# A token's number carried as a 129th column, batch 1's dispatch in a bank of its own, and the row copies moved to VectorE

## The chip, the cores and the metric

The kernel runs on one core of one Trainium2 chip. The time is the device time of one execution in microseconds (us). A core has a tensor engine (PE, with its weight loads shown apart as PEld), VectorE (DVE), ScalarE (ACT), GpSimd (POOL), and SyncE (SP), whose queue here issues most of the DMAs. Each engine takes its instructions strictly in program order; engines wait for each other through semaphores.

## What is computed

One decoder layer over 2 batches of 512 tokens of width 128: differential self-attention, cross-attention over 154 context rows, and a mixture of experts, each followed by a residual sum and a layer norm. The part that the change touches is the mixture of experts:

```python
probs = softmax(xf @ Wr + br)
topw, topi = top_k(probs, 2); topw = topw / sum(topw)
# per expert e:
h = gelu(xf @ Wi_e + bi_e) * sigmoid(xf @ Wg_e + bg_e)      # width 512
r = xf + (h @ Wo_e + bo_e)
y_e = (r - mean(r)) * rsqrt(var(r) + EPS) * g_e + b_e
out = sum over the two chosen experts of weight * y_e
```

There are 8 experts, and each token goes to two of them, so a batch has 1,024 token-expert pairs.

## The kernel before

Attention and cross-attention fill the first 313 us. The expert stage then works on tiles of 128 slots. A batch's 1,024 pairs are sorted by expert into 15 tiles (`GT`), each with rows of one expert only; 30 tiles in all (`TILES`), batch 0 first.

**Dispatch of a batch.** PE turns the normalised rows `x2` (`turn_x2`, L1709) and makes the router's logits (`logits`, L1715). DVE takes them (`take_logits`, L1204), ACT the exponentials, DVE picks the two experts (`pick_first`, `pick_second`), PE counts places (`prefix`, L1734), and DVE makes each pair's slot number (`take_slots`, L1242) and the table of tiles and experts (`map_tiles`, L1261). POOL scatters the x rows into the `slots` buffer in DRAM with 8 indirect DMAs (`scatter`, L907), and SP loads them back as tiles (`load_rows`, L553). A second set of 8 indirect DMAs (`own`, L912) writes each pair's number into `owners`, which SP loads into `owner` (`load_owners`, L561): it tells where a tile's result rows go. Batch 0's dispatch lies in the cross-attention, batch 1's beside the tiles of batch 0.

**A tile n.** PE transposes the 128 rows (`turn_rows_of`, L1849, two tiles ahead), ACT copies them from PSUM to `rows_T` (`copy_rows_T`, L760), PE multiplies with the expert's two weight matrices (`up`, L1861, 16 matmuls), ACT makes gelu and tanh (`activations`, L767), DVE the product (`gated`, L1275), PE the way down (`down`, L1879, 8 matmuls, two tiles later), DVE the statistics and the scaled row (`take_down`, L1283, result `z`), and POOL scatters `z` to `results` (`store_result`, L918). The expert's weights (512 KB a tile) come in through SP into a ring of four (`load_weights`, L579): the load of tile n is issued when `up` of tile n-4 is done.

**Order.** The loops are written out by hand. PE's loop n (L1926) is `up(n)`, side work, `turn_rows_of(n+2)`, `down(n-2)`; DVE's (L1383) is `gated(n)`, side work, `take_down(n-2)`; side work is batch 1's dispatch (tiles 2 to 8), products with `beta` (four steps a batch), and from loop 24 on batch 0's end: roots, `combine`, statistics, normalise. Batch 1's side products share PSUM bank 2 with the transposed rows, so PE waits in `side_work` (L1831) for ACT's copy and in `side_taken` (L1818) for the reader of the side product before it transposes on. SP's loop puts `load_owners(1)` after the load of tile 19 (`OWNER_LOAD`), `load_rows(1)` after that of tile 15, `load_results(0)` after that of tile 22.

Of the kernel before, what the change touches and what calls it, by code (L numbers as in the profile page):

```python
# [29 lines left out]
P = 128  # L30
# [124 lines left out]
def decoder_layer(nc, A, out):  # L155
    ctx = ExitStack()
    with ctx:
# [18 lines left out]
        columns = sb("columns", [P, 2 * P + NE + 2])  # L176
# [4 lines left out]
        row_id = cut(columns, 2 * P + NE + 1, 1)  # L181

# [20 lines left out]
        x2_both = sb("x2_both", [P, 2 * T])  # L203
# [3 lines left out]
        x2 = cut(x2_both, 0, NT, D)  # L207
        x2T = cut(x2_both, 1024, T)
# [29 lines left out]
        row_ids = sb("row_ids", [P, 2 * QT + GT], I32)  # L238
# [16 lines left out]
        late_rows = sb("late_rows", [P, GT, D])  # L255
# [3 lines left out]
        sb("probs_end", [P, 10240 - 4 * 2 * F - GT * D - NB * 2 * QT * ZW - QT * P - Z_RING * ZW])  # L259
# [22 lines left out]
        sb("w_end", [P, (2 * NE - W_RING) * 2 * F])  # L282
# [3 lines left out]
        first_rows = sb("first_rows", [P, GT, D])  # L286
# [27 lines left out]
        def rest_values(b):  # L314
# [3 lines left out]
        alone_homes = [x2_both[:, :], k_late[:, :]]  # L318
# [7 lines left out]
        slots = [nc.dram_tensor(f"slots{b}", [GT * P, D], F32, kind="Internal").ap() for b in range(NB)]  # L326
        owners = [nc.dram_tensor(f"owners{b}", [GT * P, 1], I32, kind="Internal").ap() for b in range(NB)]
# [19 lines left out]
            "rest_ready", "z_ready", "gatesT_ready", "gatesT_copied", "beta_ready", "beta_added", "bias_split", "ids_loaded", "owners_filled",  # L347
# [8 lines left out]
        owned = [sem(f"owned{b}") for b in range(NB)]  # L356
        owner_loaded = [sem(f"owner_loaded{b}") for b in range(NB)]
# [88 lines left out]
        def _(sp):  # L446
# [58 lines left out]
            for i in BODIES:  # L505
# [15 lines left out]
                if i == 3:  # L521
                    sp.dma_start(row_ids[:, :], A["row_ids"]).then_inc(S["ids_loaded"], 16)
                    sp.wait_ge(S["ids_loaded"], 16)
                    for b in range(NB):
                        sp.dma_start(owners[b].rearrange("(p t) o -> p (t o)", p=P),
                                     row_ids[:, 2 * QT:2 * QT + GT]).then_inc(S["owners_filled"], 16)
                if i in (4, 6):
                    sp.dma_start(slots[i // 2 - 2].rearrange("(t p) d -> p t d", p=P),
                                 x1[:, 2:3, :].broadcast_to([P, GT, D])).then_inc(S["slots_zeroed"], 16)
# [31 lines left out]
            def load_owners(b):  # L561

                sp.wait_ge(owned[b], 16 * 2 * QT)
                sp.dma_start(owner[:, b, :], owners[b].rearrange("(t p) o -> p (t o)", p=P),
                             allow_slow_non_contiguous=True).then_inc(owner_loaded[b], 16)

# [26 lines left out]
            load_owners(0)  # L593
            for n in range(W_RING, TILES):
# [5 lines left out]
                if n == OWNER_LOAD:  # L600
                    load_owners(1)
# [12 lines left out]
        def _(act):  # L614
# [195 lines left out]
        def _(pool):  # L810
# [96 lines left out]
            def scatter(b, t):  # L907

                for k in range(2):
                    nc.gpsimd.indirect_dma_start(slots[b], slot_index(b, t, k), x2[:, b * QT + t, :], None).then_inc(scattered[b], 16)  # L910

            def own(b, t):  # L912

                for k in range(2):
                    nc.gpsimd.indirect_dma_start(owners[b], slot_index(b, t, k),
                                                 row_ids[:, QT * k + t:QT * k + t + 1], None).then_inc(owned[b], 16)

            def store_result(n):  # L918
# [3 lines left out]
                pool.wait_ge(owner_loaded[b], 16)  # L922
# [7 lines left out]
            for t in range(QT):  # L930
                scatter(0, t)
# [1053 lines left out]
```

## Time and profile before

| | us |
|---|---|
| median of 3 runs | 455.93 (452.99 to 456.46) |
| the profiled execution, its own time | 457.72 |
| its span | 455.9 |
| expert stage: first `up` to last `z` | 313 to 438.4 |
| PE, DVE, ACT, POOL busy | 396.8, 289.1, 224.9, 137.5 |

The span is the time from the first to the last instruction that the profiler recorded; the execution's own time is 1.8 us more. A PE that is busy is not a PE at its peak, since matmuls overlap. PEclk is the clock granted to the tensor engine, 1.00 being 2.4 GHz and 0.50 being 1.2 GHz.

### The profile page before, as it was taken

Reading aid. Unit: us, or ns where it says so; the run is one execution under the profiler, and the core shown is the slowest. Engines: PE = TensorE matmul, PEld = TensorE weight load, DVE = VectorE, ACT = ScalarE, POOL = GpSimd, SP = SyncE. Lnnn points to the kernel's source line nnn. Section 1 sums busy time; section 2 is a strip of 40 time slices with the busy share of each in tenths; the row PEclk is TensorE's granted clock in tenths of the full one; section 3 lists DMA queues with packets and bytes.
Section 4 is the critical chain, followed back from the end, with each engine's and each line's share of the span. In section 5 each row is a group of like instructions: output and inputs, shape, how many; then the busy total and the mean of one; then the engine's idle time right before and its main releaser. Section 6 shows DMA issues by size and latency. Waiting matters only on the chain.

```text
span 455.9 us, 9687 instructions
## 1 busy us (share of the span) xinstructions
PE 396.8 (87%) x3635; PEld 320.9 (70%) x3656; DVE 289.1 (63%) x748; ACT 224.9 (49%) x561; POOL 137.5 (30%) x202
## 2 busy tenths in 40 slices
PE   6788999999999999999999899997869999499820
PEld 3465666666666668666999667996868989399710
DVE  7579888878888786644864246313467546237936
ACT  3632775665666667356000352205566767258500
POOL 8100424464456252000000000624034765213230
PEclk9799999999999999999999999999889999779955
DMA  5773253221101000100000006730444795646020
GB/s 154 221 229 83 56 124 114 71 83 32 26 27 46 5 3 1 59 1 1 1 0 1 1 0 164 236 105 2 142 149 136 228 188 83 203 141 195 14 77 23
DMA packets 42638, 39.08 MB, mean 86 GB/s; under 512 B 10978, under 2 KB 37711, under 8 KB 42592
## 3 DMA queue, kind: packets, MB, share of 16 engines
q1 hardware_dynamic: 40048, 35.92, 28.2%
q0 software_dynamic: 1984, 2.13, 1.5%
q8 instruction: 30, 0.49, 0.5%
q10 hardware_dynamic: 560, 0.40, 0.4%
q14 instruction: 16, 0.13, 0.1%
HBM read 29.48 MB, written 9.75 MB: 86 GB/s over the span
## 4 chain that ended last, share of the span: by engine, by line
PE 68%; DVE 17%; ACT 8%; issue 5%; DMA 2%; SPq 0%; POOLq 0%; DVEq 0%; ACTq 0%
PE bank L1549 8%; DVE neg_max L1079 8%; PE duo L1501 6%; PE bank L1797 5%; PE bank L1534 5%; PE duo L1875 5%; PE duo L1797 4%; PE bank L1894 4%; PE duo L1705 3%; PE bank L1875 3%; PE duo L1505 2%; PE duo L1651 2%; PE bank L1466 2%; ACT gate L783 2%; PE duo L1603 2%
## 5 line engine op out<-in xcount | busy, mean ns | idle before, releaser
L703 ACT ACTIVATE probs<-bank 128x512 f32<-128x512 f32 x160 | 87.7, 600 | 47.6 <-PE bank L1534 46.7
L1079 DVE TENSOR_REDUCE neg_max<-duo 128x2 f32<-128x1024 f32 (+2 forms) x96 | 96.6, 1036 | 12.7 <-PE duo L1505 12.6
L890 POOL TENSOR_SCALAR_AFFINE_SELECT probs<-probs 128x512 f32<-128x512 f32 x64 | 40.4, 635 | 98.7 <-ACT probs L703 98.6
L923 POOL DMA_INDIRECT results<-z,owner x30 | 31.6, 1055 | 73.9 <-DVE z L1295 59.5
L910 POOL DMA_INDIRECT slots<-x_both,slots_i x16 | 15.8, 986 | 105.2 <-DVE slots_i L1259 100.6
L1280 DVE SCALAR_TENSOR_TENSOR hidden<-gate,gelu 128x512 f32<-128x512 f32 x30 | 20.7, 691 | 36.6 <-PE bank L1894 23.4
L1549 PE MATMUL bank<-probs,v_now 128*32 128x128 f32 (+2 forms) x896 | 41.3, 322 | 0.0
L1875 PE MATMUL duo<-rows_T,w_ring 128*128 128x128 f32 x240 | 33.3, 298 | 7.7 <-issue 6.6
L1875 PEld LDWEIGHTS duo<-rows_T,w_ring 128*128 128x128 f32 x240 | 31.7, 213 | 8.1 <-issue 6.8
L1175 DVE TENSOR_REDUCE xneg<-duo 128x3 f32<-128x462 f32 (+1 forms) x48 | 27.0, 582 | 14.7 <-PE duo L1653 14.4
L1894 PE MATMUL bank<-wo_all,hidden 128*128 x240 | 34.8, 292 | 0.0
L720 ACT COPY wkv<-bank 128x512 f32<-128x512 f32 x16 | 8.6, 589 | 48.8 <-PE bank L1697 48.8
L1549 PEld LDWEIGHTS bank<-probs,v_now 128*32 128x32 f32 x896 | 23.8, 109 | 12.2 <-issue 6.2
L1894 PEld LDWEIGHTS bank<-wo_all,hidden 128*128 128x128 f32 x240 | 31.7, 206 | 0.9
L1875 PE MATMUL bank<-rows_T,w_ring 128*128 128x128 f32 x240 | 30.2, 280 | 0.0
L1797 PE MATMUL bank<-early,probs 128*128 128x65 f32 (+2 forms) x208 | 30.0, 284 | 0.0
L1505 PE MATMUL duo<-maskb,identb 128*128 128x128 bf16 (+2 forms) x176 | 29.8, 243 | 0.0
L1875 PEld LDWEIGHTS bank<-rows_T,w_ring 128*128 128x128 f32 x240 | 29.0, 198 | 0.0
L777 ACT ACTIVATE gelu<-duo,bias_cols 128x128 f32<-128x128 f32 x60 | 17.1, 368 | 22.2 <-PE duo L1875 21.0
L1797 PEld LDWEIGHTS bank<-early,probs 128*128 128x128 f32 x208 | 27.2, 191 | 0.5
L1501 PE MATMUL duo<-x_both,stacks 128*128 128x128 bf16 (+3 forms) x120 | 23.8, 296 | 4.1 <-DVE neg_max L1079 2.5
L1501 PE MATMUL duo<-k_late,stacks 128*128 128x128 bf16 (+3 forms) x120 | 23.8, 297 | 3.5 <-DVE neg_max L1079 1.2
(253 smaller groups left out, 808.5 us busy)
## 6 DMA issues: line engine op xcount, KB each, us to landing
w_ring<-in_Wig SPq DMA_DIRECT2D x30, 512.0 KB
stacks<-scratch SPq DMA_DIRECT2D x16, 128.0 KB, 2.1
wo_all<-in_Wo_e SPq DMA_DIRECT2D x4, 512.0 KB, 5.7
slots<-x SPq DMA_DIRECT2D x2, 960.0 KB, 5.0
scratch<-early SPq DMA_DIRECT2D x6, 256.0 KB, 4.1
gathered<-results SPq DMA_DIRECT2D x4, 260.0 KB, 4.4
scratch<-x SPq DMA_DIRECT2D x4, 256.0 KB, 2.4
x_both<-scratch SPq DMA_DIRECT2D x32, 32.0 KB, 1.8
```

The source lines that it names most:

```text
L703: nc.scalar.activation(to, source, ACT.Exp).then_inc(S["exp_done"], 1)
L890: nc.gpsimd.affine_select(out=blocks, in_=blocks, compare_op=ALU.is_ge, fill=0.0, base=0, pattern=[[0, QT], [1, P]], channel_multiplier=-1 ...
L923: nc.gpsimd.indirect_dma_start(results[b], bass.IndirectOffsetOnAxis(owner[:, b, t:t + 1], 0), z[:, n % Z_RING, :], None, bounds_check=2 * ...
L1079: nc.vector.tensor_reduce(neg_max[:, s % 2, heads[0]:heads[-1] + 1, qt], source, AX.X, ALU.max, negate=True).then_inc(S["slot_free"], 1)
L1175: nc.vector.tensor_reduce(xneg[:, t, HPC * c:HPC * c + w], bank[ring[m % QT_CHUNKS % len(ring)]][:, 0:w * KC].rearrange("p (h s) -> p h s" ...
L1501: nc.tensor.matmul(to[:, at:at + w], stacks[:, b, 0, qt * P:(qt + 1) * P], k_alone[b][:, h, 0:w], start=(at == 0), stop=False, skip_group_ ...
L1505: ins = nc.tensor.matmul(to, identb[:, :], maskb[:, :].unsqueeze(1).broadcast_to([P, each, P]), start=False, stop=True, skip_group_check=True)
L1534: ins = nc.tensor.matmul(to[:, at:at + k * P], k_alone[b][:, h, j * P:(j + 1) * P], stacks[:, b, 0, t * P:(t + k) * P], start=(at == 0), s ...
L1549: ins = nc.tensor.matmul(bank[6][32 * h:32 * h + 32, t * P:(t + k) * P], v_now[:, s % 2, j, h // 2, :], pr[s % 2][:, h, col:col + k * P], ...
L1797: ins = nc.tensor.matmul(bank[3 + c][:, at:at + 65 * heads], xprobs[:, tile, t * P:(t + 1) * P], vblock[:, NB - 1 - b, own:own + 65 * head ...
L1875: ins = nc.tensor.matmul(to[:, f * P:(f + 1) * P], w_ring[:, n % W_RING, m * F + f * P:m * F + (f + 1) * P], rows_T[:, n % 2, :], start=Tr ...
L1894: ins = nc.tensor.matmul(home[:, 0:D], hidden[:, n % 2, f * P:(f + 1) * P], wo_flat[:, bass.ds(places_of[n] * (FT * D) + f * D, D)], start ...
```

## The change

- A row in `slots` has 129 numbers (`XW`): the 128 of x2 and the pair's number plus one. The two pairs of a token have different numbers, so a second copy of the rows, `x2_second`, is made by POOL, and the 129th columns are written by two small POOL copies. `own`, `owners` and `load_owners` are gone; DVE reads the numbers out of the loaded tiles (`read_owners`, three small instructions a batch).
- Batch 1's side products go to bank 1 (`SIDE_BANK`). PE no longer waits in `side_taken`. Batch 1's steps stand one or two loops later, `prefix(1)` after `down`, and on DVE ahead of `gated(n)`; the gate weights are cut off from `pick_second` and stand three loops later. Batch 0's end starts at loop 21 instead of 24.
- `copy_rows_T` moves from ACT to DVE, at the head of each DVE loop.
- The ring of `z` has 6 places instead of 4.

```diff
-ROWS_T_BANK, DOWN_BANK = 2, [6, 7]
-Z_RING = 4
+SIDE_BANK, ROWS_T_BANK, DOWN_BANK = 1, 2, [6, 7]
+Z_RING, XW = 6, D + 1
-ROWS_LOAD, OWNER_LOAD, RESULTS_LOAD = 15, 19, 22
-LOGITS_TILE, PICK_TILES, SLOTS_TILE, TILE_MAP_TILE, BIAS_TILE = 2, (3, 4), 5, 6, 8
-SCATTER_AFTER, OWN_AFTER = 4, (3, 5, 7, 9)
-BETA_TILES = [(9, 10, 11, 12), (18, 19, 20, 21)]
-GATHER_AFTER, COMBINE_TILE = GT + 3, GT + 9
+ROWS_LOAD, RESULTS_LOAD = 15, 22
+X2T_TILE, LOGITS_TILE, EXP_TILE, PICK_TILES, SLOTS_TILE, TILE_MAP_TILE, GATES_TILE, BIAS_TILE = 2, 3, 3, (4, 5), 6, 7, 9, 10
+SCATTER_AFTER, OWNER_TILE = 4, GT
+BETA_TILES = [(11, 12, 13, 14), (16, 17, 18, 19)]
+COMBINE_TILE = 21
...
             load_rows(0)
-            load_owners(0)
...
                 if n == ROWS_LOAD:
                     load_rows(1)
-                if n == OWNER_LOAD:
-                    load_owners(1)
...
+            def scatter(b, k):
+                for t in range(QT):
+                    nc.gpsimd.indirect_dma_start(slots[b], slot_index(b, t, k),
+                                                 (x2_rows, x2_second)[k][:, b * QT + t, :], None).then_inc(scattered[b], 16)
...
+            second_copy(0)
             pool.wait_ge(S["slots_ready"], 1)
+            scatter(0, 0)
+            pool.wait_ge(S["second_copied"], 1)
+            scatter(0, 1)
+            second_copy(1)
...
+            def read_owners(b):
+                for n in range(2):
+                    dve.wait_ge(rows_loaded[b][n], 16)
+                number, far = spread[:, 0:GT], spread[:, GT:2 * GT]
+                link(nc.vector.tensor_scalar(far, slot_rows[b][:, :, D], 0.0, float(1 << 20), ALU.is_equal, ALU.mult))
+                link(nc.vector.scalar_tensor_tensor(out=number, in0=slot_rows[b][:, :, D], scalar=-1.0, in1=far, op0=ALU.add, op1=ALU.add))
+                nc.vector.tensor_copy(owner[:, b, :], number).then_inc(S["owner_ready"], 1)
+            def copy_rows_T(n):
+                dve.wait_ge(S["xT_ready"], n + 1)
+                if n >= 2:
+                    dve.wait_ge(S["up_ready"], 2 * (n - 1))
+                nc.vector.tensor_copy(rows_T[:, n % 2, :], bank[ROWS_T_BANK][:, P * (n % 2):P * (n % 2 + 1)]).then_inc(S["xT_copied"], 1)
...
             for n in range(1, TILES + 2):
+                if n + 2 < TILES:
+                    copy_rows_T(n + 2)
+                if n == LOGITS_TILE:
+                    take_logits(1)
+                if n == PICK_TILES[0]:
+                    pick_first(1)
+                if n == PICK_TILES[1]:
+                    pick_second(1)
+                if n == SLOTS_TILE:
+                    take_slots(1)
                 if n < TILES:
                     gated(n)
...
-                if n == 1:
+                if n == X2T_TILE:
                     turn_x2(1)
                 if n >= 2:
                     down(n - 2)
+                if n == SLOTS_TILE:
+                    pe.wait_ge(S["gate_exp_in"], NB)
+                    prefix(1)
```

The program's order at three places, as built. First DVE, one loop without side work (loop 17 before, loop 20 of the change; `hidden` is `gated`, the four rows from `left` to `z` are `take_down`). Before:

```order
L1280 SCALAR_TENSOR_TENSOR hidden<-gate,gelu 128x512 [waits down_ready,tanh_done]
L1291 SCALAR_TENSOR_TENSOR left<-late_rows,bank 128x128 [waits z_stored3,down_ready]
L1293 BN_STATS small<-left 128x6 [waits dve_step]
L1294 BN_AGGR z<-small 128x2 [waits dve_step]
L1295 SCALAR_TENSOR_TENSOR z<-left,z,bank 128x128 [waits dve_step]
```

And in the change:

```order
L1271 COPY rows_T<-duo 128x128 [waits up_ready,xT_ready]
L1278 SCALAR_TENSOR_TENSOR hidden<-gate,gelu 128x512 [waits down_ready,tanh_done]
L1289 SCALAR_TENSOR_TENSOR left<-late_rows,bank 128x128 [waits z_stored0,down_ready]
L1291 BN_STATS small<-left 128x6 [waits dve_step]
L1292 BN_AGGR z<-small 128x2 [waits dve_step]
L1293 SCALAR_TENSOR_TENSOR z<-left,z,bank 128x128 [waits dve_step]
```

A copy that waits for PE's transpose now heads the loop. Second PE, around batch 1's `prefix` (first row: end of an `up`; `columns,first_rows` is the transpose, `expert_rows` opens `down`). Before:

```order
L1875 MATMUL bank<-rows_T,w_ring 128x128 x3
L1739 MATMUL duo<-both,tri_ones 128x32 [waits both_ready,xT_copied]
L1742 MATMUL duo<-both,tri_ones 128x24
...
L1745 MATMUL duo<-both,tri_ones 128x8 x4
L1858 MATMUL duo<-columns,first_rows 128x128 [waits xT_copied,rows_loaded01]
L1890 MATMUL bank<-expert_rows,select 128x256 [waits z_ready]
```

And in the change:

```order
L1869 MATMUL duo<-rows_T,w_ring 128x128 x3
L1852 MATMUL duo<-columns,first_rows 128x128 [waits xT_copied,rows_loaded01]
L1884 MATMUL bank<-expert_rows,select 128x256 [waits z_ready]
...
L1888 MATMUL bank<-wo_all,hidden 128x128
L1746 MATMUL duo<-both,tri_ones 128x32 [waits both_ready,gate_exp_in]
L1749 MATMUL duo<-both,tri_ones 128x24
...
L1752 MATMUL duo<-both,tri_ones 128x8 x4
```

The product that needs DVE's choice went behind `down`, and a loop later. Third SP's queue behind the load of tile 19. Before:

```order
L584 DMA w_ring<-in_Wig 128x1024
L564 DMA owner<-owners 128x15x1 [waits owned1]
L584 ISA [waits up_ready]
L584 DMA w_ring<-in_Wig 128x1024
...
L571 DMA gathered<-results 128x4x130 [waits z_stored2,z_stored3,z_stored1,z_stored0]
```

And in the change:

```order
L571 DMA w_ring<-in_Wig 128x1024
L571 ISA [waits up_ready]
L571 DMA w_ring<-in_Wig 128x1024
...
L558 DMA gathered<-results 128x4x130 [waits z_stored3,z_stored4,z_stored2,z_stored5,z_stored1,z_stored0]
```

The wait for `owned1` that stood ahead of the loads of tiles 20 to 22 is gone.

## Rows read from the trace of the kernel before

**Rows 1.** The page's first line.
```profile
span 455.9 us, 9687 instructions
```

**Rows 2.** Stretches of the expert stage: engines' busy times, granted clock, DMA share, GB/s.
```profile
core 0: us, PE busy (x) PEld busy (x) DVE busy (x) ACT busy (x) POOL busy (x), PEclk, DMA share, GB/s
...
333.00:358.20 25.20, 20.30 (x179) 19.69 (x178) 16.80 (x68) 16.68 (x65) 10.57 (x11) 0.93 0.48 150
358.20:385.10 26.90, 25.82 (x221) 24.56 (x220) 15.02 (x43) 18.62 (x74) 18.99 (x20) 1.00 0.83 171
385.10:406.60 21.50, 14.88 (x90) 13.90 (x90) 6.12 (x18) 7.51 (x29) 4.19 (x5) 0.76 0.51 157
406.60:426.90 20.30, 20.30 (x184) 20.15 (x183) 15.76 (x59) 15.63 (x61) 6.02 (x6) 1.00 0.47 140
426.90:438.50 11.60, 6.68 (x45) 5.73 (x43) 9.47 (x36) 2.66 (x10) 5.04 (x5) 0.83 0.12 35
```

**Rows 3.** Timeline of PE from 318: start, length, line, what, idle before and releaser.
```profile
321.29 0.66 PE L1712 MATMUL bank<-columns,x_both 128*128 128x128 f32 x4 [3.06 <-DVE x_both L986]
321.78 3.48 PE L1875 MATMUL duo<-rows_T,w_ring 128*128 128x128 f32 x16
```

**Rows 4.** Timeline of PE at batch 1's places.
```profile
338.94 0.18 PE L1739 MATMUL duo<-both,tri_ones 128*128 128x32 bf16 x1 [4.03 <-DVE both L1233]
```

**Rows 5.** Waits of SP's queue: in total, times, longest.
```profile
SPq L564 <- DMA owners<-row_ids,slots_i: 34.5, 2, 19.6
```

**Rows 6.** Timeline of SP's queue from 385.
```profile
389.56 0.38 SPq L564 DMA_DIRECT2D owner<-owners  x1
390.21 2.36 SPq L584 DMA_DIRECT2D w_ring<-in_Wig  x3
```

**Rows 7.** Timeline of PE from 388: `up` of tile 20.
```profile
394.95 3.76 PE L1875 MATMUL duo<-rows_T,w_ring 128*128 128x128 f32 x16 [6.62 <-issue]
```

**Rows 8.** Timeline of all engines, tiles 24 to 26, in the undisturbed stretch.
```profile
412.92 0.69 DVE L1280 SCALAR_TENSOR_TENSOR hidden<-gate,gelu 128x512 f32<-128x512 f32 x1 [1.18 <-ACT gate L783]
413.53 0.28 DVE L1291 SCALAR_TENSOR_TENSOR left<-late_rows,bank 128x128 f32<-128x128 f32 x1
...
414.39 0.35 DVE L1295 SCALAR_TENSOR_TENSOR z<-left,z,bank 128x128 f32<-128x128 f32 x1
414.47 1.05 PE L1894 MATMUL bank<-wo_all,hidden 128*128 x8
...
415.36 1.95 PE L1875 MATMUL bank<-rows_T,w_ring 128*128 128x128 f32 x16
...
415.63 0.32 ACT L765 COPY rows_T<-duo 128x128 f32<-128x128 f32 x1
...
416.52 1.14 ACT L777 ACTIVATE gelu<-bank,bias_cols 128x128 f32<-128x128 f32 x4 [0.57 <-DVE hidden L1280]
...
417.37 1.05 PE L1894 MATMUL bank<-wo_all,hidden 128*128 x8
...
417.53 1.16 ACT L783 ACTIVATE gate<-bank,bias_cols 128x128 f32<-128x128 f32 x4
```

**Rows 9.** DVE's side work as stretches: length, busy, instructions, PEclk, DMA share, GB/s.
```profile
332.20:334.30 2.10, 1.76 (x10) 1.00 0.61 155
337.45:339.95 2.50, 2.15 (x14) 0.81 0.19 74
342.20:344.60 2.40, 2.09 (x12) 0.95 0.01 3
347.85:349.75 1.90, 1.73 (x10) 1.00 0.28 76
444.90:452.75 7.85, 6.97 (x38) 0.50 0.00 0
```

**Rows 10.** Timeline of PE from 430: the last `down`.
```profile
434.91 0.40 PE L1890 MATMUL bank<-expert_rows,select 96*128 96x256 bf16 x1 [1.41 <-DVE z L1295]
```

**Rows 11.** DMA issues: times, KB each, median us from issue to landing.
```profile
late_rows<-slots SPq DMA_DIRECT2D x1, 192.0 KB, 4.8
owner<-owners SPq DMA_DIRECT2D x2, 7.5 KB, 3.9
```

More of the change, by code:

```diff
@@ L927, in _, with second_copy @@
             pool.wait_ge(S["slots_zeroed"], 16 * NB)
-            pool.wait_ge(S["owners_filled"], 16 * NB)
-            pool.wait_ge(S["slots_ready"], 1)
-            for t in range(QT):
-                scatter(0, t)
-            pool.wait_ge(rows_loaded[0][1], 16)
-            for t in range(QT):
-                own(0, t)
+            pool.wait_ge(S["st_ready"], UNITS * STEPS)
+            for k, rows in enumerate((x2_rows, x2_second)):
+                nc.gpsimd.tensor_copy(rows[:, :, D].rearrange("p (b t) -> p b t", b=NB),
+                                      token_id[:, k:k + 1, :].broadcast_to([P, NB, QT])).then_inc(S["ids_set"], 1)
+            pool.wait_ge(S["ids_set"], 2)
+            def second_copy(b):
+                own = slice(b * QT, (b + 1) * QT)
+                pool.wait_ge(S["x2_ready"], b + 1)
+                nc.gpsimd.tensor_copy(x2_second[:, own, 0:D], x2[:, own, :]).then_inc(S["second_copied"], 1)
+            second_copy(0)
+            pool.wait_ge(S["slots_ready"], 1)
+            scatter(0, 0)
+            pool.wait_ge(S["second_copied"], 1)
+            scatter(0, 1)
+            second_copy(1)
             for n in range(TILES):
@@ L938, in _ @@
                     pool.wait_ge(S["slots_ready"], 2)
-                    for t in range(QT):
-                        scatter(1, t)
-                if n - SCATTER_AFTER in OWN_AFTER:
-                    own(1, OWN_AFTER.index(n - SCATTER_AFTER))
+                    scatter(1, 0)
+                    pool.wait_ge(S["second_copied"], 2)
+                    scatter(1, 1)
         @block.vector
@@ L1828, in side_taken @@
                         step = BETA_TILES[b].index(n)
-                        pe.wait_ge([S["gatesT_copied"], S["beta_added"]][step // 2], 2 * b + step % 2 + 1)
-            def side_work(n):
-                if n == LOGITS_TILE:
-                    pe.wait_ge(S["xT_copied"], n + 2)
-                    logits(1)
-                if n == SLOTS_TILE:
-                    pe.wait_ge(S["xT_copied"], n + 2)
-                    prefix(1)
-                if n == BIAS_TILE:
-                    pe.wait_ge(S["xT_copied"], n + 2)
-                    bias_columns(1)
-                for b in range(NB):
-                    if n in BETA_TILES[b]:
-                        side_taken(n - 1)
-                        pe.wait_ge(S["xT_copied"], n + 2)
-                        step = BETA_TILES[b].index(n)
+                        if step:
+                            pe.wait_ge([S["gatesT_copied"], S["beta_added"]][(step - 1) // 2], 2 * b + (step - 1) % 2 + 1)
+                        elif b:
+                            pe.wait_ge(S["beta_added"], 2 * b)
+                        else:
+                            pe.wait_ge(S["bias_copied"], NB)
                         (turn_gates if step < 2 else beta_rows)(b, step % 2)
@@ L1856, in turn_rows_of @@
                     pe.wait_ge(S["xexp_done"], NB * XT)
[L1857 to L1858 removed]
+                nc.tensor.transpose(bank[ROWS_T_BANK][:, P * (n % 2):P * (n % 2 + 1)], slot_rows[b][:, t, 0:D],
                                     ident).then_inc(S["xT_ready"], 1)
```

115 lines of the change are left out of this document (43 added, 72 removed).

## The prediction, made before the change was timed

> **What bounds the kernel now.** I read the span first [rows 1], then the expert stage cut into stretches at the starts of `up` [rows 2], then for each stretch what PE waits for. The profiled execution took 457.72 us (span 455.9 and 1.8 around it), 1.8 over the median 455.93: I sum against 457.72 and move the result down by that.
>
> The undisturbed cadence stands in two `down`s of neighbouring tiles: 414.47 and 417.37, **2.90 us a tile**, clock 1.00 [rows 8]. DVE needs less: `hidden` to `left` is 0.61 (412.92 to 413.53), `left` to the end of `z` 1.21 (to 414.39 + 0.35), so 1.82 a tile without side work. PE sets the pace where nothing stops it. Thirty tiles at 2.90 are 87 us; the stage takes 125.5, 313.0 to 438.5. The difference is in stops, which the stretches show by PE's busy time and clock: 0.93, 1.00, **0.76**, 1.00, 0.83 [rows 2].
>
> The stops: 3.06 us for the second batch's normalised rows, after which `up` of tile 2 takes 3.48 instead of 1.95 [rows 3, 8]; 4.03 for DVE's choice (`both`) [rows 4]; and the largest, 6.62 before `up` of tile 20, which then also runs slow, 3.76 [rows 7]. The wait table's releaser for that one reads "issue", so I looked at the transfer side. SP's queue stood at `load_owners` for 34.5 us in two waits, the longer 19.6 [rows 5]; `owner` went out at 389.56 and only behind it, at 390.21, the weights of a tile that was due [rows 6]. So a small index load held the weights. That stretch of 21.5 us holds three tiles: 8.7 of work, 6.6 of the visible stop, 6.2 of other waits and low clock. The tail, 11.6 us from the last `up` to the last `z`, has a wait of PE for DVE's `z` (1.41 [rows 10]) and clock 0.83.
>
> **The change, stretch by stretch.** Prices first. The copy of transposed rows on DVE has no row. Below: 0.28, DVE's `left`, of the same shape and with a PSUM input; above: ACT's copy itself, 0.32 [rows 8]. I take 0.30. DVE then needs 1.82 + 0.30 = **2.12 a tile**, still under 2.90; its room for side work sinks from 1.08 to 0.78 a tile. ACT is relieved of 0.32 a tile and is not the bound. Batch 1's dispatch on DVE is 2.1 + 2.5 + 2.4 + 1.9 = 8.9, the first four stretches of [rows 9]; a batch's end 7.85, the fifth, plus some four instructions of `normalise` at 0.28, about 1.05: also 8.9.
>
> *A, `up(0)` to `up(5)`, 20.0 before.* PE no longer stands at x2 in loop 1. But the copy of tile 3's rows is on DVE behind `gated(0)`, the norm and `read_owners`; the norm ends at about 321.3 [rows 3], three small instructions and the copy make that 322.2, so `up(3)` starts there, and is followed by a slow tile as `up(2)` was (5.4 us before, 321.8 to 327.2). A stop of the same cause moves one tile later. I take 0.8 gained; ends 0 and 3.06.
>
> *B, `up(5)` to `up(11)`, 25.2 before.* The wait of 4.03 for `both` goes, since `prefix` moved a loop later and PE does not wait in `side_taken`. Late next is DVE: six tiles at 2.12 are 12.7, and its dispatch 8.9, in sum 21.6, against PE's 6 x 2.90 + 0.3 = 17.7. **Gain 3.6**; ends 0 (PE stops for the same product) and 7.5 (PE's sum).
>
> *C, `up(11)` to `up(19)`, 26.9 before.* 3.36 a tile at clock 1.00. Waits for the ring of `z` go (six places), four `beta` steps come in, and batch 1's rows are awaited at tile 15. I take 0; ends -3.9 (below) and 3.7 (8 x 2.90).
>
> *D, `up(19)` to `up(22)`, 21.5 before.* `load_owners` left SP's queue, so the weights of tiles 20 to 22 go out as the ring's places come free, as all the others do. Three tiles are 8.7; I add 0.6 for side products. **Gain 12.2**; ends 0 (another wait of the queue instead) and 12.8.
>
> *E, `up(22)` to `up(29)`, 20.3 before.* Batch 0's end now stands from loop 21 on, all of it beside tiles. DVE: 7 x 2.12 + 8.9 = 23.7, over PE's 20.3. **Loss 3.4**; ends 0, if loops 21 and 22 take their part in D, and -3.4.
>
> *F, last `up` to last `z`, 11.6 before.* With the side work done, what is left is the chain: first gelu 1.16 behind `up`'s start (415.36 to 416.52), gelu and tanh to 418.69 (2.17), `gated` 0.69, `down` 1.05, `take_down` 1.21, all [rows 8]: 6.3, and one earlier `take_down` ahead, 7.5. **Gain 4.1**; ends 0 and 5.3.
>
> The end behind the last `z` (batch 1's own) keeps its instructions: 0. Before 313 us I change nothing: POOL's `second_copy` runs while DVE works out the places, the column copies wait only for old work, and the zeroing is four bytes wider a row. `second_copy`, the 129-number rows and `scatter` stand ahead of the loads of batch 0's rows; that the stage starts late by one POOL copy, about 1 us by my estimate from DVE's 0.28 for a quarter of it, stays in the range. POOL loses sixteen indirect DMAs, eight of which stood between `store_result` instructions; nothing queued behind it is late any more than before.
>
> Sum: 0.8 + 3.6 + 0 + 12.2 - 3.4 + 4.1 = **17.3**. 457.72 - 17.3 = 440.4; against the median, 438.6. I say **439**.
>
> **Where a page speaks against it.** The transfer of rows changes from 512 to 516 bytes a row. Before, the first three tiles of `late_rows` land 4.8 us after their issue [rows 11], and my sum takes the wider ones to land as fast, with an upper end from the nearest row of small pieces: `owner`, 1,920 pieces of four bytes in 3.9 us [rows 11], so at most 3.9 more. By that the sum would be 441.0 instead of 438.6. No run so far shows it, as all rows before were 512 bytes.
>
> **Rivals.**
> 1. *The rows land late.* Tile 15 then waits up to 3.9 us more, and the stop in D had up to 6.2 of slow work behind it; a stop of 3.9 instead of 6.6 would have 6.2 x 3.9/6.6 = 3.7. 438.6 + 3.9 + 3.7 = **446**. For: batch 1's rows are loaded behind the load of tile 15's weights and are needed by PE two tiles ahead. Against: the scatters are issued at tile 4, so only the load itself can be late, and its weights' load is four tiles ahead of its use. Chance 0.12.
> 2. *Slower: stop-and-go.* In B and E, DVE, not PE, is paced, in 6 + 7 = 13 tiles; PE then has a gap in each. If the gaps drop the granted clock to 0.50, a tile pays what `up` paid: 3.48 - 1.95 = 1.53 there, and with `down` and transposes about 2.3 (1.53 x 2.90/1.95). The 17.3 are eaten from the 8th such tile (17.3/2.3 = 7.5), and from the 10th it is over 1% slower; all 13 give 438.6 + 29.9 = **468**. For: clock 0.76 and 0.83 where waits are long [rows 2]. Against: 358 to 385 at 3.36 a tile, with gaps of half a microsecond, kept 1.00. Chance 0.07.
> 3. *The queue waits all the same.* SP's queue still has `load_rows(1)` behind batch 1's scatters and `load_results(0)` behind its stored results. If one of these stands where `load_owners` stood, the 12.2 of D are not had: 438.6 + 12.2 = **451**. For: the wait before was 19.6 long, and the scatters now come a loop later. Against: the scatters are issued at tile 4 and have ten tiles to land, and the results wait keeps its place behind the load of tile 22, seven tiles after batch 0's last. Chance 0.14.
>
> **How the numbers follow.** My forecast has 0.62, the rivals 0.33, and 0.05 is for what I do not see. A measurement of this kernel tells about 1%, 4.6 us, from no change. The forecast and the first rival are faster by over 1%, and a little of the third: 0.77. Same: most of the third and the mild half of the second, 0.15. Slower: 0.08. The range runs from 434 (438.6 less the 3.9 that B has to its better end, and 0.7 of the 2.3 that A has) to 451 (third rival).
>
> **What would show it.** Right: no wait of SP's queue on index numbers; `up(19)` to `up(22)` within 10 us at clock 1.00; a DVE copy of 0.28 to 0.32 in each loop; `up(5)` to `up(11)` near 21.6 with PE's waits put down to DVE; the last `z` 7 to 8 us behind the last `up`. Wrong, each with its own sign: PEclk under 0.9 in B or E (second rival); a wait of `up(15)` or of its transpose for `rows_loaded` (first); SP's queue at the load of rows or results for over 5 us while PE idles (third); a copy on DVE of 0.4 or more would put DVE over 2.9 in each tile with side work, and lengthen B and E by 0.1 a tile and more.

## The result, and the profile after

The changed kernel took **440.85 us** (median of 4 runs, 438.49 to 442.95) against 455.77 of the kernel before in the same comparison: ratio 0.968, 95% interval 0.961 to 0.976. The forecast was 439, range 434 to 451. The sum of its terms, 438.6, came out 2.3 us short. That it is so near is in part luck: one stretch was 6.7 us longer than forecast, and three were 1 to 3 us shorter.

The profiled execution took 442.55 us. First the page's first line, then the stretches of the expert stage, cut at the same `up`s as before; the last row ends 0.3 us ahead of the end of the last `z` (length, then busy time and instructions of PE, PEld, DVE, ACT, POOL, then granted clock, DMA share, GB/s).

```profile
span 440.7 us, 9690 instructions
```

```profile
312.56:330.18 17.62, 14.05 (x127) 13.85 (x125) 12.38 (x49) 13.62 (x39) 1.64 (x3) 1.00 0.35 125
330.18:349.22 19.04, 18.41 (x175) 17.91 (x174) 17.00 (x72) 14.49 (x55) 8.78 (x9) 1.00 0.58 192
349.22:382.86 33.64, 31.24 (x231) 29.63 (x230) 18.56 (x60) 17.95 (x67) 13.53 (x15) 0.85 0.55 175
382.86:392.34 9.48, 9.48 (x84) 9.21 (x83) 6.49 (x20) 6.10 (x23) 2.41 (x3) 1.00 0.70 220
392.34:415.24 22.90, 21.06 (x184) 20.20 (x183) 20.41 (x81) 15.14 (x57) 7.08 (x7) 1.00 0.47 143
415.24:422.80 7.56, 5.29 (x45) 4.80 (x43) 5.29 (x18) 2.71 (x11) 3.25 (x4) 0.98 0.03 7
```

| stretch | before | forecast | after |
|---|---|---|---|
| A, up(0) to up(5) | 20.0 | 19.2 | 17.6 |
| B, to up(11) | 25.2 | 21.6 | 19.0 |
| C, to up(19) | 26.9 | 26.9 | **33.6** |
| D, to up(22) | 21.5 | 9.3 | 9.5 |
| E, to up(29) | 20.3 | 23.7 | 22.9 |
| F, to the last `z` | 11.6 | 7.5 | 7.8 |

The stage began 0.5 earlier (312.56), and what lies behind the last `z` takes 17.6 (17.5 before). D is what [rows 5 to 7] let hope: the loads of tiles 16 to 22 go out one after another, and PE is busy for 9.48 of 9.48 us. C has a stop that C did not have before. In the kernel before, the first transpose of batch 1's rows waited for nothing:

```profile
367.32 0.27 PE L1858 MATMUL duo<-columns,late_rows 128*128 128x128 f32 x1
```

PE's timeline of the change there (start, length, what, and in brackets the idle time before and its releaser), with SP's load of the rows:

```profile
355.93 0.91 SPq L551 DMA_DIRECT2D late_rows<-slots  x2
```

```profile
359.90 0.33 PE L1852 MATMUL duo<-columns,late_rows 128*128 128x128 f32 x1 [1.86 <-DMA late_rows<-slots]
...
361.91 3.75 PE L1869 MATMUL duo<-rows_T,w_ring 128*128 128x128 f32 x16 [0.54 <-issue]
...
368.93 3.06 PE L1869 MATMUL bank<-rows_T,w_ring 128*128 128x128 f32 x16
```

The transpose of tile 15 waits 1.86 us for its rows. They are late because SP's queue, come to their load, stands for batch 1's scatters; first the kernel before, then the change (in total, times, longest):

```profile
SPq L558 <- DMA slots<-x_both,slots_i: 0.7, 1, 0.7
```

```profile
SPq L551 <- DMA slots<-x_second,slots_i: 4.2, 1, 4.2
```

Half a microsecond more goes while PE reads batch 1's table of tiles (the wait that says "issue"). Then `up(14)` takes 3.75 instead of 1.95, and the granted clock stands at 0.50, 1.2 GHz, for 9 us:

```profile
358.00:361.90 3.90, 1.50 (x11) 0.88 1.07 313
361.90:370.90 9.00, 8.99 (x40) 0.50 0.41 151
```

PE is busy in that second row for 8.99 of 9.00 us, and does half of what it could. This row, not the wait, is most of the 6.7: from `up(14)` to `up(16)` it is 11.0 us, and 6.7 in a second profile of the same kernel (changed_again, below), where the clock stayed at 1.00.

### The profile page after: what moved, and what is told of

Read it like the earlier page. It is cut to its first block, busy times and chain, and to the rows that moved or that the text cites. A ratio compares the mean times of both kernels' runs of the same rounds, so it can differ in the third digit from the quotient of the medians.

```text
span 440.7 us, 9690 instructions
## 1 busy us (share of the span) xinstructions
PE 393.4 (89%) x3656; PEld 316.4 (72%) x3656; DVE 296.4 (67%) x784; ACT 219.9 (50%) x531; POOL 122.0 (28%) x190
## 4 chain that ended last, share of the span: by engine, by line
PE 65%; DVE 20%; ACT 6%; issue 4%; DMA 4%; POOL 1%; SPq 0%; POOLq 0%; DVEq 0%; ACTq 0%
PE bank L1556 9%; DVE neg_max L1057 8%; PE duo L1508 7%; PE bank L1804 5%; PE bank L1541 5%; PE duo L1804 4%; PE duo L1712 3%; PE bank L1888 3%; PE duo L1869 2%; PE bank L1869 2%; PE duo L1512 2%; PE duo L1658 2%; PE bank L1473 2%; PE duo L1610 2%; PE bank L1704 2%
## 5 line engine op out<-in xcount | busy, mean ns | idle before, releaser
L891 POOL DMA_INDIRECT results<-z,owner x30 | 29.7, 991 | 63.3 <-DVE z L1293 58.1
L1153 DVE TENSOR_REDUCE xneg<-duo 128x3 f32<-128x462 f32 (+1 forms) x48 | 27.0, 581 | 14.8 <-PE duo L1660 14.4
L1888 PE MATMUL bank<-wo_all,hidden 128*128 x240 | 33.0, 282 | 0.0
L1556 PEld LDWEIGHTS bank<-probs,v_now 128*32 128x32 f32 x896 | 23.8, 109 | 12.2 <-issue 6.2
L1869 PE MATMUL duo<-rows_T,w_ring 128*128 128x128 f32 x240 | 31.1, 286 | 0.5 <-issue 0.5
L906 POOL COPY x_second<-x_both 128x512 f32<-128x512 f32 x2 | 1.2, 612 | 109.5 <-DVE x_both L964 109.5
L1888 PEld LDWEIGHTS bank<-wo_all,hidden 128*128 128x128 f32 x240 | 30.0, 196 | 0.9
L1869 PEld LDWEIGHTS duo<-rows_T,w_ring 128*128 128x128 f32 x240 | 29.7, 201 | 0.8 <-issue 0.8
L1512 PE MATMUL duo<-maskb,identb 128*128 128x128 bf16 (+2 forms) x176 | 29.8, 243 | 0.0
L1508 PE MATMUL duo<-x_both,stacks 128*128 128x512 bf16 (+3 forms) x128 | 25.5, 302 | 3.6 <-DVE neg_max L1057 2.4
L1508 PE MATMUL duo<-k_late,stacks 128*128 128x512 bf16 (+3 forms) x128 | 25.5, 301 | 2.7 <-DVE neg_max L1057 1.7
L1541 PE MATMUL bank<-stacks,k_late 128*128 128x128 bf16 (+2 forms) x224 | 26.6, 243 | 0.0
```

The costliest lines, as they stand in the source:

```text
L891: nc.gpsimd.indirect_dma_start(results[b], bass.IndirectOffsetOnAxis(owner[:, b, t:t + 1], 0), z[:, n % Z_RING, :], None, bounds_check=2 * ...
L1153: nc.vector.tensor_reduce(xneg[:, t, HPC * c:HPC * c + w], bank[ring[m % QT_CHUNKS % len(ring)]][:, 0:w * KC].rearrange("p (h s) -> p h s" ...
L1508: nc.tensor.matmul(to[:, at:at + w], stacks[:, b, 0, qt * P:(qt + 1) * P], k_alone[b][:, h, 0:w], start=(at == 0), stop=False, skip_group_ ...
L1512: ins = nc.tensor.matmul(to, identb[:, :], maskb[:, :].unsqueeze(1).broadcast_to([P, each, P]), start=False, stop=True, skip_group_check=True)
L1541: ins = nc.tensor.matmul(to[:, at:at + k * P], k_alone[b][:, h, j * P:(j + 1) * P], stacks[:, b, 0, t * P:(t + k) * P], start=(at == 0), s ...
L1556: ins = nc.tensor.matmul(bank[6][32 * h:32 * h + 32, t * P:(t + k) * P], v_now[:, s % 2, j, h // 2, :], pr[s % 2][:, h, col:col + k * P], ...
```

## The experiments

Twelve kernels ran, in three groups of four; each group had its own runs of the kernel before. The last column is the difference to the before of the same group, as these moved by 1.7 us between groups.

| run | us | before | difference |
|---|---|---|---|
| the change | 440.85 | 455.77 | -14.9 |
| changed_again | 439.78 | 456.33 | -16.6 |
| scatter_at_3 | 439.20 | 457.43 | -18.2 |
| own_earlier | 452.82 | 457.43 | -4.6 |
| copy_on_act | 435.60 | 457.43 | -21.8 |
| copy_twice | 445.88 | 457.43 | -11.6 |
| act_copy_scatter_at_3 | 433.84 | 456.33 | -22.5 |
| owner_writes_back | 443.82 | 456.33 | -12.5 |
| owner_load_late_ring_6 | 450.70 | 456.33 | -5.6 |
| ring_of_4 | 442.37 | 456.99 | -14.6 |
| end_of_batch_0_at_24 | 442.62 | 456.99 | -14.4 |
| dispatch_a_loop_earlier | 442.21 | 456.99 | -14.8 |
| act_copy_scatter_at_3_places_early | 432.29 | 456.99 | **-24.7** |

The unaltered change itself gave -14.9 and -16.6. So a variant's difference is read to about 2 us by the whole, and finer by the stretches of its profile, which in B, D, E and F repeat to 0.1:

| run | A | B | C | D | E | F |
|---|---|---|---|---|---|---|
| the change | 17.6 | 19.0 | 33.6 | 9.5 | 22.9 | 7.8 |
| changed_again | 19.3 | 19.0 | 29.5 | 9.5 | 22.9 | 7.8 |
| scatter_at_3 | 20.4 | 18.9 | 27.4 | 9.5 | 22.9 | 7.8 |
| copy_on_act | 16.4 | 18.4 | 31.2 | 9.5 | 20.8 | 7.8 |
| copy_twice | 19.6 | 20.2 | 33.9 | 9.5 | 24.8 | 7.8 |
| act_copy_scatter_at_3 | 16.4 | 18.4 | 29.8 | 9.5 | 20.8 | 7.9 |
| the same, places early | 16.4 | 18.6 | 26.5 | 9.5 | 20.8 | 7.8 |
| owner_writes_back | 17.6 | 19.0 | 32.3 | 10.7 | 22.9 | 7.8 |
| ring_of_4 | 18.9 | 19.0 | 30.2 | 9.5 | 22.9 | 7.9 |
| end_of_batch_0_at_24 | 20.5 | 19.0 | 31.5 | 9.5 | 21.7 | 10.0 |
| dispatch_a_loop_earlier | 22.6 | 19.0 | 29.5 | 9.5 | 22.9 | 7.8 |
| before | 19.9 | 25.2 | 26.9 | 21.5 | 20.3 | 11.6 |
| own_earlier | 19.9 | 25.2 | 34.3 | 11.1 | 20.3 | 11.6 |
| owner_load_late_ring_6 | 19.7 | 25.3 | 28.4 | 10.9 | 21.7 | 11.6 |

### Was D the owner numbers in SP's queue?

**own_earlier**, the kernel before with

```diff
-SCATTER_AFTER, OWN_AFTER = 4, (3, 5, 7, 9)
+SCATTER_AFTER, OWN_AFTER = 4, (2, 3, 4, 5)
```

> The kernel before with one line moved: POOL writes batch 1's owner numbers behind tiles 6 to 9 instead of 7, 9, 11, 13. Theory (SP's queue stood behind the owner numbers and held the weights of tiles 20 to 22; that was the 12 us of the stretch from up(19) to up(22)): SP's wait at the owner load falls from 19.6 to under 3, the stretch takes 9 to 10 instead of 21.5, the whole is 442 to 447. Rival (another wait of the queue or of POOL takes its place, stores behind the owner writes stop DVE at the ring of four): the stretch stays over 15 or the time comes back at tiles 6 to 12; 450 to 456.

The stop did not go, it moved, and the whole is in the rival's range: D fell to 11.1, C rose from 26.9 to 34.3. SP's wait at the load is 13.6 us, not under 3. The last write of numbers was issued 7 us sooner, and SP's load went out at 389.04, as late as before (389.56, [rows 6]). The last write in the kernel before:

```profile
383.10 0.96 POOL L915 DMA_INDIRECT owners<-row_ids,slots_i  x1 [0.30 <-issue]
```

In own_earlier, POOL, SP, DVE and PE:

```profile
375.89 0.96 POOL L915 DMA_INDIRECT owners<-row_ids,slots_i  x1 [0.30 <-issue]
```

```profile
389.04 0.38 SPq L564 DMA_DIRECT2D owner<-owners  x1
```

```profile
389.29 0.29 DVE L1291 SCALAR_TENSOR_TENSOR left<-first_rows,bank 128x128 f32<-128x128 f32 x1 [4.49 <-DMA results<-z,owner]
```

```profile
390.56 0.40 PE L1890 MATMUL bank<-expert_rows,select 96*128 96x256 bf16 x1 [2.88 <-DVE z L1295]
```

From 376.85, the end of that issue, to 389.04 the writes were on their way: 12 us. In the kernel before it was 5.5 (384.06 to 389.56). What the earlier issue gained, the landing took. The stores of results land late too, so DVE waits for a place in the ring of four, and PE for DVE: that is most of the rise of C.

**owner_load_late_ring_6**, the kernel before with

```diff
-Z_RING = 4
+Z_RING = 6
-ROWS_LOAD, OWNER_LOAD, RESULTS_LOAD = 15, 19, 22
+ROWS_LOAD, OWNER_LOAD, RESULTS_LOAD = 15, 22, 22
```

> The kernel before with two numbers altered: the load of batch 1's owner numbers stands behind the load of tile 22's weights instead of tile 19's, and the ring of z has six places. Theory (the 12 us of the stretch from up(19) to up(22) come from the weights of tiles 20 to 22 standing behind the owner numbers in SP's queue; a ring of six hides the late stores): the stretch takes 9 to 11 us instead of 21.5, the whole is 10 to 13 us less than before. Rival 1 (the numbers land so late that DVE then stands for stores of tile 15 on): the stretch gets short, but 4 to 8 us come back in tiles 21 to 24; 4 to 8 less than before. Rival 2 (the stop has another cause): unchanged within 2 us.

D is 10.9, as the theory said: with nothing ahead of them in SP's queue, the weights of tiles 20 to 22 are in time. But C and E are 1.5 and 1.4 longer than before, and the whole gains 5.6 (8.0 between the two profiled executions), not 10 to 13; the size is that of the first rival, though the time did not come back where that one put it. The place in the queue and the ring of six were not run apart.

**owner_writes_back**, the change with batch 1's number writes again, which nobody reads:

```diff
+            def own(t):
+                for k in range(2):
+                    nc.gpsimd.indirect_dma_start(owners, slot_index(1, t, k), token_id[:, k, t:t + 1], None).then_inc(owned, 16)
...
+                if n - SCATTER_AFTER in (3, 5, 7, 9):
+                    own((3, 5, 7, 9).index(n - SCATTER_AFTER))
+            pool.wait_ge(owned, 16 * 2 * QT)
```

> The changed kernel with batch 1's eight indirect writes of four-byte numbers put back on POOL, behind the stores of tiles 7, 9, 11 and 13 as before, into a buffer that nobody reads; only the end waits for them. Theory (these writes themselves are slow to land and hold the stores of results behind them in POOL's queue; what stopped the kernel before was who waited for that): the stores of tiles 8 to 15 land in 7 to 10 us instead of 3 to 5, with a ring of six nothing stops, the whole within 2 us of the changed kernel. Rival 1 (POOL's eight issues, 1.27 us each, stop DVE at the ring): 3 to 8 us longer, with waits of DVE for stores. Rival 2 (the writes cost nothing; the slow landing of before came from the loads beside them): stores land in 3 to 5 us as in the changed kernel.

The stores land late, as the theory said (11.2 us, past its 7 to 10); the whole is not within 2 us, since the theory left out the larger thing. DMA issues between 364 and 386 (KB each, median us from issue to landing), with the hardware queue's line ahead (packets, MB, share of 16 engines). Of changed_again, without the writes:

```profile
q1 hardware_dynamic: 2235, 4.65, 64.2%
...
w_ring<-in_Wig SPq DMA_DIRECT2D x7, 512.0 KB, 3.4
...
results<-z,owner POOLq DMA_INDIRECT x6, 3.4
```

With them:

```profile
q1 hardware_dynamic: 811, 2.97, 96.5%
...
w_ring<-in_Wig SPq DMA_DIRECT2D x5, 512.0 KB, 12.3
results<-z,owner POOLq DMA_INDIRECT x7, 11.2
```

**The weights land in 12.3 us instead of 3.4**, though they are on another queue, and the queue's packets fill 96.5% of the engines' time with fewer bytes. Eight DMAs of 128 four-byte pieces, 4 KB in all, do that; they are issued from 357.8 to 376.5, five of them within the stretch shown. It costs the change 4 us (443.82 against 439.78 in the same group; 2.4 by difference to the first run of the change). D is 1.2 longer, and single `up`s wait 0.7 to 0.9 us; the profile puts these waits to "issue", and that they are for weights is my reading. In owner_load_late_ring_6 the weights of the same stretch land in 11.3.

### The stop at tile 15

**scatter_at_3**: `SCATTER_AFTER` 3 instead of 4.

> The changed kernel with one number moved: POOL scatters batch 1's rows behind the store of tile 3 instead of tile 4, so it no longer stands 2.5 us for tile 4's z while the slot numbers are there. Theory (the stop before tile 15's transpose is the chain slot numbers, eight scatters, landing, load): the scatters start about 3.5 us earlier, the rows' load goes out near 352.5 instead of 355.9, the wait of 1.86 us is gone, and with it the fall of the clock; up(11) to up(19) takes 27 to 28 us instead of 33.6, the whole 434 to 436. Rival 1 (the stretch is long for the beta steps and PE's own work, or the clock falls without the wait): up(11) to up(19) stays over 31, the whole 439 to 441. Rival 2 (the stores held up behind the scatters stop DVE at the ring of z): a wait of DVE on z stores near tile 10, 438 to 441.

No wait for rows, C 27.4 in place of 33.6 and 29.5, as the theory said; SP stands 1.9 us for the scatters, not 4.2, and from `up(11)` to the issue of the rows' load it is 4.5 us (352.15 to 356.61) instead of 6.7 (349.22 to 355.93). The load did not go out near 352.5, though, and the whole is 1.6 to 3.3 us better by difference, not 5 to 7: in the profiled run A was 20.4, which takes back 2.8. A's spread has a cause of its own: after the 3.6 us stop of PE in the first tiles the clock fell to 0.50 in some executions. That is the same row in two kernels:

```profile
323.53 1.95 PE L1869 MATMUL bank<-rows_T,w_ring 128*128 128x128 f32 x16
```

```profile
325.19 3.33 PE L1869 MATMUL bank<-rows_T,w_ring 128*128 128x128 f32 x16
```

The first is the change, the second scatter_at_3, `up(3)` in both, behind waits of 3.57 and 3.58 us. PE from 324 to 326 in the two (length, busy time and instructions, clock):

```profile
324.00:326.00 2.00, 2.00 (x21) 1.00 0.00 0
```

```profile
324.00:326.00 2.00, 2.00 (x11) 0.50 0.00 0
```

**changed_again**, unaltered.

> The changed kernel once more, unaltered, so that the variants beside it stand against it under the same conditions. Both theories: 438 to 443. The theory that the first tiles have a chance in them (a stop of 3.6 us after which the clock falls in some executions and not in others) expects its runs to spread over some 3 us.

439.20 to 440.12: a spread of 0.9, not of some 3. Its profile still differs from that of the change: `up(3)` takes 3.36 instead of 1.95, and it shows that the fall of the clock at tile 14 is not fixed either: rows awaited for 2.04, the table of tiles read for 0.74, and the 9 us behind at full clock:

```profile
359.40:363.40 4.00, 1.35 (x10) 1.00 0.82 218
363.40:372.40 9.00, 8.96 (x77) 1.00 0.71 253
```

77 PE instructions in 9 us, against 40 in the change's row above.

**dispatch_a_loop_earlier**: the change with the old loop numbers of batch 1's dispatch.

```diff
-X2T_TILE, LOGITS_TILE, EXP_TILE, PICK_TILES, SLOTS_TILE, TILE_MAP_TILE, GATES_TILE, BIAS_TILE = 2, 3, 3, (4, 5), 6, 7, 9, 10
+X2T_TILE, LOGITS_TILE, EXP_TILE, PICK_TILES, SLOTS_TILE, TILE_MAP_TILE, GATES_TILE, BIAS_TILE = 1, 2, 2, (3, 4), 5, 6, 9, 10
```

> The changed kernel with batch 1's dispatch one loop earlier, at the loops where it stood before; bank 1 and the places within the loops stay as changed. Theory (the wait of 4 us for DVE's choice went because the products stand a loop later than the choice's loop and behind down, not because of the bank): up(5) to up(11) is 21 to 24 us instead of 19.0 with a wait of PE for both or for a copy of rows behind the picks; the rows come 2 to 3 us earlier, so the stop at tile 15 is gone; the whole within 2 us of the changed kernel. Rival (the bank and the order within the loop did it): up(5) to up(11) stays at 19, no stop at tile 15, the whole 432 to 436.

The theory on B fell: no wait for `both`, B 19.0. The wait of 4.03 [rows 4] went by the bank, the order within the loop or the gate weights cut off from the choice, not by the later loop; which of these three is not told apart. Both theories had the stop at tile 15 gone; it stayed (1.95 us for the rows), and the whole cannot be told from the change. POOL's scatters stand behind the store of tile 4 here too. What the later loop does is in A: 22.6 instead of 17.6 and 19.3, as PE stands 4.24 us for x2 in loop 1 and the clock falls (0.50 from 320 to 328).

```profile
319.99 1.11 PE L1719 MATMUL bank<-columns,x_both 128*128 128x128 f32 x4 [4.24 <-DVE x_both L964]
```

**ring_of_4**: `Z_RING` 4 instead of 6.

> The changed kernel with four places for z instead of six. Theory (once the owner writes are gone, stores land in 3 to 6 us; only behind the eight scatters, where POOL is 10 us late, a place is missing): DVE waits for a store near tiles 8 to 10, up(5) to up(11) or up(11) to up(19) 2 to 5 us longer, the whole 441 to 446. Rival 1 (the ring of six was worth nothing): 438 to 441, no wait on stores. Rival 2 (the stop at tile 15 swallows it, since PE then waits less for the rows): a wait on stores shows, and the whole is the same within 1.5 us.

One wait of DVE for a store, 2.8 us; PE then waits 1.43 for DVE's copy of the gates instead of 1.86 to 2.04 for the rows. This is the second rival: B, D, E and F are the same to 0.1, and the whole cannot be told from the change.

### The copy on VectorE, and batch 0's end

**copy_on_act**: the function and its calls back on ScalarE, behind `activations(n)`.

```diff
             for n in range(TILES):
                 activations(n)
+                if n + 2 < TILES:
+                    copy_rows_T(n + 2)
```

> The changed kernel with the copies of the transposed rows back on ScalarE, behind the activations of each tile; everything else as changed. Theory (in the stretches where DVE sets the pace, up(5) to up(11) and up(22) to up(29), the copy costs DVE 0.28 a tile; elsewhere it is hidden; and copy 3 no longer stands behind the norm): 1.5 to 2 us shorter in each of the two, 1 to 3 in the first tiles, the whole 435 to 438. Rival (the copy stands behind activations that wait for DVE and PE, so PE waits for it in every tile, and the move was worth something): 442 to 448, with waits of PE for ScalarE's copy of 0.3 us and more per tile.

E is 20.8 instead of 22.9, B 0.6 shorter (1.5 to 2 were expected), A 1.2 to 2.9 shorter; 5 to 7 us by difference, although PE comes earlier and waits 3.33 us for the rows in C. **The move of the copy to VectorE was a loss.** In E PE has next to nothing to wait for:

```profile
388.57:409.33 20.76, 20.54 (x183) 20.13 (x182) 18.82 (x74) 16.18 (x64) 7.20 (x7) 1.00 0.53 155
```

**copy_twice**: each copy done twice on DVE.

```diff
+                link(nc.vector.tensor_copy(rows_T[:, n % 2, :], bank[ROWS_T_BANK][:, P * (n % 2):P * (n % 2 + 1)]))
```

> The changed kernel with each copy of transposed rows done twice on DVE, the second behind the first: 0.28 to 0.35 us more a tile on DVE. Theory (DVE paces only two stretches, 13 tiles): each of these 13 tiles is 0.3 longer, the others are not, the whole 444 to 446. Rival 1 (DVE's work is hidden everywhere): 440 to 442. Rival 2 (the copy stands in the way of PE in every tile, as it waits for the transpose and PE waits for it): 0.3 in all 30 tiles, 449 to 451.

B 1.2 and E 1.9 longer, D and F not at all (A and C differ by more between two profiles of one kernel): DVE paces those two stretches, as the theory has it. PE's clock stays at 1.00 there:

```profile
331.90:352.10 20.20, 18.38 (x174) 17.88 (x173) 18.33 (x76) 14.46 (x55) 8.99 (x10) 1.00 0.55 181
395.50:420.30 24.80, 21.45 (x184) 20.27 (x183) 22.25 (x87) 15.16 (x57) 7.29 (x7) 1.00 0.44 130
```

**end_of_batch_0_at_24**: `COMBINE_TILE` 24 instead of 21.

> The changed kernel with batch 0's end from loop 24 on, as before, instead of loop 21. Theory (DVE paces the tiles beside which this work stands; earlier it costs up(22) to up(29) 2.6 us, later it would stand between the last tiles and the last z): up(22) to up(29) 20.5 to 22, but the last z 10 to 12 us behind the last up instead of 7.8, the whole 1 to 3 us longer than the changed kernel. Rival (the place is indifferent, the sum of DVE's work counts): within 0.7 us.

E 1.2 shorter, F 2.1 longer: 0.9 worse by these stretches, small, as expected; the whole alone does not tell it from the change.

### Putting it together

**act_copy_scatter_at_3**: copy_on_act and scatter_at_3 in one.

> The changed kernel with both: the copies of the transposed rows on ScalarE, and batch 1's scatters behind the store of tile 3. Theory (the two are independent: the copy on DVE costs some 5 us, in the tiles where DVE sets the pace and at the first stop; the scatter's place some 6 us at tile 15): up(11) to up(19) 27 to 28 us, up(22) to up(29) 20.3 to 21, the whole 428 to 432. Rival (what one frees, the other had already freed; the rows are then awaited all the same since PE comes still earlier): 433 to 437.

433.84, in the rival's range: the rows are awaited for 0.75 still, since PE comes earlier, and with the 0.74 of the table the clock fell again (`up(14)` 3.55).

```profile
357.15 0.33 PE L1851 MATMUL duo<-columns,late_rows 128*128 128x128 f32 x1 [0.75 <-DMA late_rows<-slots]
...
359.25 3.55 PE L1868 MATMUL duo<-rows_T,w_ring 128*128 128x128 f32 x16 [0.74 <-issue]
```

**act_copy_scatter_at_3_places_early**: on top of it

```diff
-                if n == GT - 1:
+                if n == GT - 4:
                     places_of = places_of + load_places(1)
```

> The variant with the copies on ScalarE and the scatters behind tile 3, and PE's reading of batch 1's table of tiles (0.74 us of PE's sequencer ahead of up(14), right behind the wait for the rows) moved three loops earlier. Theory (two stops within 2 us of each other let the clock fall at tile 14; apart they do not): no up at under full speed there, up(11) to up(19) 27 to 28.5 us instead of 29.8, the whole 430 to 433. Rival (the clock falls with the wait for the rows alone, or by chance): within 1 us of the variant without it, 433 to 435.

C is 26.5, and PE does not stop for 20 us:

```profile
350.00:370.00 20.00, 20.00 (x176) 1.00 0.75 234
```

432.29 (431.76 to 432.81), ratio 0.945 [0.943 to 0.948] to before: the fastest of all, 8 to 10 us better than the change. In this profile the rows were in time too, so which of the two stops let the clock fall is not told apart.

## Why the prediction was right

**D, 12.2 forecast, 12.0 measured: the size right, the cause right for the stretch and not for the whole.** I read the stop as a place in SP's queue, and within D that is most of it: with the place gone and the writes kept, D is 10.9 (owner_load_late_ring_6, with a ring of six). The total of [rows 5] hid that its longest wait, 19.6, was batch 0's; batch 1's was 34.5 - 19.6 = 14.9, from 374.7 on. Nor did SP stand for the index *load*, but for the *writes* that it reads: of the 14.9, 9.4 went until the last of them was issued (384.06) and 5.5 until it had landed. What I left out is what the writes do outside of D. They slow the weights' own landing, from 3.4 to 12.3 where they were put back. With the place taken away the whole gains 5.6, not 12; putting only the writes back takes 4.0 (owner_writes_back). I gave the sixteen writes no price. The row that said more stood in my own group: `owner<-owners`, 1,920 four-byte pieces, 3.9 us for 7.5 KB, where 192 KB took 4.8 [rows 11]. The Trainium skill ("DMA: Bandwidth & Descriptors", the table of specifications) gives 512 bytes as the least size for line rate and says that smaller pieces are read, modified and written. The traces agree that four-byte writes are dear (12.3 against 3.4 for the weights beside them); that this is the mechanism, and why it slows another queue's loads, no run here shows.

**C, 0 forecast, 6.7 lost, past the -3.9 that I gave as its worse end: the step that failed.** I wrote that the scatters "have ten tiles to land". Counted in time, PE came to `up(11)` 8.9 us earlier (358.16 before, 349.22 after), and the rows' load went out only 5.5 us earlier (361.41 to 355.93). I had taken the gains of A and B and not moved what C waits for. The last scatters, before and in the change:

```profile
359.07 0.96 POOL L910 DMA_INDIRECT slots<-x_both,slots_i  x1 [0.31 <-issue]
```

```profile
352.21 0.96 POOL L883 DMA_INDIRECT slots<-x_second,slots_i  x1 [0.30 <-issue]
```

Their issue ended 6.9 us earlier (360.03 and 353.17), but the load followed 2.8 us behind it instead of 1.4: the scatters were longer in landing. It is 2.7 to 4.4 us in all eleven kernels with the wider rows, 1.3 to 1.4 in the three with the old ones. Batch 0's were quicker in the change (4.0 against 4.6), so that the width is the cause is not shown.

The first rival named the right place for another reason, the rows' *load*, and that is no slower here. Before, then the change:

```profile
late_rows<-slots SPq DMA_DIRECT2D x1, 768.0 KB, 7.8
late_rows<-slots SPq DMA_DIRECT2D x1, 192.0 KB, 4.8
```

```profile
late_rows<-slots SPq DMA_DIRECT2D x1, 774.0 KB, 6.6
late_rows<-slots SPq DMA_DIRECT2D x1, 193.5 KB, 3.9
```

Batch 0's loads took 5.8 and 2.8 against 5.1 and 2.5. By the rule of the Trainium skill that I weighed ("DMA: Bandwidth & Descriptors", the section on how a descriptor splits into AXI transactions), 7.2 instead of 4.8 was to come, as an estimate; the measurement decides against it for these transfers. By that rule a 516-byte row touches three pieces, never four. And not all rows before were 512 bytes: `gathered` comes in pieces of 130 numbers, 520 bytes, 260 KB in 4.4 us.

The price of such a stop was too small and too sure. In proportion to its length, as I had it (3.7 of slow work for 3.9), 1.86 of wait would cost 1.8 more; it cost some 4.4 in this execution, and nothing in changed_again.

**A and B, 4.2 too long.** In A I charged a slow tile behind the stop; it came in changed_again (19.3) and not here (17.6). My 322.2 for `up(3)` was 323.5, since the x2 product and a `down` stand ahead of it. In B a loop of DVE is shorter than my 2.12, as the copies that head loops 4, 8, 9 and 10 show:

```profile
329.38 0.29 DVE L1271 COPY rows_T<-duo 128x128 f32<-128x128 f32 x1
...
344.48 0.28 DVE L1271 COPY rows_T<-duo 128x128 f32<-128x128 f32 x1
...
346.39 0.28 DVE L1271 COPY rows_T<-duo 128x128 f32<-128x128 f32 x1
...
349.54 0.29 DVE L1271 COPY rows_T<-duo 128x128 f32<-128x128 f32 x1
```

The loop without side work takes 1.91 (344.48 to 346.39). Six loops with the whole dispatch take 20.2, not 21.6; and they begin 0.8 ahead of `up(5)` (330.18) and end 0.3 behind `up(11)`, which is the other 1.1.

**E, 3.4 lost forecast, 2.6 measured; F, 4.1 and 3.8.** I had added up durations. The copy lasts 0.28, but the next instruction starts 0.20 behind its start:

```profile
340.95 0.28 DVE L1271 COPY rows_T<-duo 128x128 f32<-128x128 f32 x1
341.15 0.68 DVE L1278 SCALAR_TENSOR_TENSOR hidden<-gate,gelu 128x512 f32<-128x512 f32 x1
```

With the 1.91 of a whole loop, 7 x 1.91 + 8.9 = 22.3, against 22.9, in which DVE also waits 0.89 for ACT. DVE as the bound of E was the right reading.

**The rivals.** Stop-and-go did not come: B and E, paced by DVE, kept clock 1.00, with twice the copies too. The third came in part, in C and not in D: "SP's queue still has `load_rows(1)` behind batch 1's scatters", and it stood there 4.2 us instead of 0.7; what came late by it were the rows, not the weights.

So 440.85 stands within 2 us of the forecast because D and F were right and because, by luck, most of C's error was offset by A, B and E (1.6, 2.6 and 0.8).

## What to carry to other kernels

When a change takes time out of one stretch, move every later wait's clock by it: whatever does not come earlier by as much can be the next stop. Price a DMA of small pieces by what it does to the landing of the others, not by its issue; look at the landing times of unrelated transfers in that window. And before giving work to an engine "with room", ask in which stretches that room is already taken.

## What was not expected of the hardware

Eight indirect DMAs of 128 four-byte pieces raised the landing of 512 KB weight loads on another queue from 3.4 to 12.3 us. The granted clock after a stop of PE is not the same in each execution: 3.57 and 3.58 us of waiting were followed by 1.00 in one profile and 0.50 in another; in the same kernel, 1.86 + 0.54 were followed by 0.50 and 2.04 + 0.74 by 1.00, and in act_copy_scatter_at_3 0.75 + 0.74 by 0.50.
